# Parts of unequal size in the two top-two expert layers of a mixed network

## The diff under test

The parts are given for each layer: (12, 15, 9) chunks in m1, (9, 15, 12) in m7, (18, 18) as before in m3. Tiles, groups and counts become lists with one entry for each part; the tiles are 31, 37, 25 in m1 and 25, 37, 31 in m7, 93 as before, in 25 groups where there were 24. In m1 the second led part is judged on five convolution tiles in place of four, and ranked one step later. The paced moves are 102 in place of 96, and the paces follow from their numbers.

```diff
-PARTS = {1: 2, 2: 3}
+SHARES = {"m1": (12, 15, 9), "m3": (18, 18), "m7": (9, 15, 12)}
+TOP = {"m1": 2, "m3": 1, "m7": 2}
-TILES = {top: (top * (NTOK // PARTS[top]) + E * 127) // 128 for top in (1, 2)}
+TILES = {name: [(TOP[name] * share * 128 + E * 127) // 128 for share in shares] for name, shares in SHARES.items()}
...
-            n = b * NT // 3 + t
-            return OC * (n + 2) - 0.1 if n < NT * 2 // 3 - 1 else OC * (n + 2) + 0.2
+            n = sum(SHARES["m1"][:b]) // CH + t
+            return OC * (n + 2) - 0.1 if n < sum(SHARES["m1"][:2]) // CH - 1 else OC * (n + 2) + 0.2
...
-        following, loads = follow(Lead(judge_at, 2, (OC * 7 - 0.2, OC * 11 - 0.2), 2, END, 0, OC * 7 + 1.0, 1.3), x_ready, send_paced)
+        following, loads = follow(Lead(judge_at, 2, (OC * 7 - 0.2, OC * 12 - 0.2), 2, END, 0, OC * 7 + 1.0, 1.3), x_ready, send_paced)
...
-    expert_at = [(lead.end + 5.0 if lead else 26.0 + SENT) + tiles * COST * b for b in range(parts)]
+    expert_at = [(lead.end + 5.0 if lead else 26.0 + SENT[0]) + run_of[b] * COST for b in range(parts)]
...
-    MOVES = NP * top
-    PACED = 2 * (parts - 1) * MOVES
+    sends = [(b, n, k) for b in range(parts) for n in range(share[b]) for k in range(top)]
+    paced_sends = [move for move in sends if move[0] > 0]
+    paced_fetches = [move for move in sends if move[0] < parts - 1]
+    PACED = len(paced_sends) + len(paced_fetches)
...
     def begun(move):
 
-        half = PACED // 2
-        between = min((parts - 1) * tiles - 3, (first_move + parts * tiles - 5) // 2)
+        half, until = len(paced_sends), run_of[parts] - 5
+        between = min(run_of[parts - 1] - 3, max(tiles[0] + 3, first_move + (until - first_move) * half // PACED))
         if move < half:
             return first_move + move * (between - first_move) // half
-        return between + (move - half) * (parts * tiles - 5 - between) // half
+        return between + (move - half) * (until - between) // (PACED - half)
 
     def fetched_at(b, i):
 
         if b == parts - 1:
-            return expert_at[b] + tiles * COST + 6.0 + i * SENT / TP
-        return max(expert_at[b + 1] + 6.0, expert_at[0] + begun((parts - 1 + b) * MOVES + i * MOVES // TP) * COST) + 2.0
+            return expert_at[b] + tiles[b] * COST + 6.0 + i * SENT[b] / TP[b]
+        move = len(paced_sends) + (chunk_of[b] + i * CH) * top
+        return max(expert_at[b + 1] + 6.0, expert_at[0] + begun(move) * COST) + 2.0
```

More of the change, by code:

```diff
@@ L56 @@
 GROUP = 4
-PARTS = {1: 2, 2: 3}
+SHARES = {"m1": (12, 15, 9), "m3": (18, 18), "m7": (9, 15, 12)}
+TOP = {"m1": 2, "m3": 1, "m7": 2}
 JUDGED = C + E
-TILES = {top: (top * (NTOK // PARTS[top]) + E * 127) // 128 for top in (1, 2)}
-SLOTS = {top: -(-TILES[top] // GROUP) * GROUP for top in (1, 2)}
+TILES = {name: [(TOP[name] * share * 128 + E * 127) // 128 for share in shares] for name, shares in SHARES.items()}
+TILE_GROUPS = {name: [-(-tiles // GROUP) for tiles in of_parts] for name, of_parts in TILES.items()}
+SLOTS = max(max(of_parts) for of_parts in TILE_GROUPS.values()) * GROUP
+ROOMS = max(len(shares) for shares in SHARES.values())
 ROUND = 12582912.0
@@ L93 @@
     ("identity", 128), ("ones", 128), ("group_mean", 128),
-    ("earlier", 128), ("tile_number", SLOTS[2]), ("order", E), ("lower", E * E),
+    ("earlier", 128), ("tile_number", SLOTS), ("order", E), ("lower", E * E),
     ("same_head", 128), ("own_head", HG), ("channel_scale", 1), ("tap5", 7), ("tap3", 7),
@@ L855, in mixture @@
     G = GROUP
[L856 to L860, removed]
+    share = SHARES[name]
+    parts = len(share)
+    TP = [n // CH for n in share]
+    tiles, groups = TILES[name], TILE_GROUPS[name]
+    ran = lambda counts: [sum(counts[:b]) for b in range(len(counts) + 1)]
+    chunk_of, tile_of, run_of, group_of = ran(share), ran(TP), ran(tiles), ran(groups)
     HID = 256 if gated_unit else 512
@@ L863, in mixture @@
     OWN = w_in.shape[1] // E
-    SENT = 1.3 * NP * top
+    SENT = [1.3 * n * top for n in share]
     COST = 1.45 if gated_unit else 1.95
@@ L872, in judge_at @@
         return lead.judge_at(b, t) if b < led else from_end + 26.0 * (b - led) + t
-    judged_at = [judge_at(b, TP - 1) + 1.0 for b in range(parts)]
+    judged_at = [judge_at(b, TP[b] - 1) + 1.0 for b in range(parts)]
     rank_at = [lead.rank_at[b] if b < led else judged_at[b] + 8.0 for b in range(parts)]
@@ L877, in mixture @@
     send_gap = lead.send_gap if lead else 1.3
-    expert_at = [(lead.end + 5.0 if lead else 26.0 + SENT) + tiles * COST * b for b in range(parts)]
+    expert_at = [(lead.end + 5.0 if lead else 26.0 + SENT[0]) + run_of[b] * COST for b in range(parts)]
+    experts_end = expert_at[-1] + tiles[-1] * COST
     weights_at = [judged_at[b] + (8.5 if lead else 16.0) for b in range(parts)]
-    MOVES = NP * top
-    PACED = 2 * (parts - 1) * MOVES
+    sends = [(b, n, k) for b in range(parts) for n in range(share[b]) for k in range(top)]
+    paced_sends = [move for move in sends if move[0] > 0]
+    paced_fetches = [move for move in sends if move[0] < parts - 1]
+    PACED = len(paced_sends) + len(paced_fetches)
     first_move = lead.sends_from if lead else 0
     def begun(move):
-        half = PACED // 2
-        between = min((parts - 1) * tiles - 3, (first_move + parts * tiles - 5) // 2)
+        half, until = len(paced_sends), run_of[parts] - 5
+        between = min(run_of[parts - 1] - 3, max(tiles[0] + 3, first_move + (until - first_move) * half // PACED))
         if move < half:
             return first_move + move * (between - first_move) // half
-        return between + (move - half) * (parts * tiles - 5 - between) // half
+        return between + (move - half) * (until - between) // (PACED - half)
     def fetched_at(b, i):
         if b == parts - 1:
-            return expert_at[b] + tiles * COST + 6.0 + i * SENT / TP
-        return max(expert_at[b + 1] + 6.0, expert_at[0] + begun((parts - 1 + b) * MOVES + i * MOVES // TP) * COST) + 2.0
+            return expert_at[b] + tiles[b] * COST + 6.0 + i * SENT[b] / TP[b]
+        move = len(paced_sends) + (chunk_of[b] + i * CH) * top
+        return max(expert_at[b + 1] + 6.0, expert_at[0] + begun(move) * COST) + 2.0
     s = Stage(nc, name)
@@ L901, in mixture @@
     XIN, RING, HELD = 3, 4, 3
-    tokens = [room[:, :, :].rearrange("p r w -> p (r w)")[:, b * NP * C:(b + 1) * NP * C].rearrange("p (n c) -> p n c", c=C) for b in both]
+    tokens = [room[:, :, :].rearrange("p r w -> p (r w)")[:, chunk_of[b] * C:chunk_of[b + 1] * C].rearrange("p (n c) -> p n c", c=C) for b in both]
     rows, others, stats, total, apart, squared, var, shifted, inv_var, rstd, scale, shift = ({} for _ in range(12))
@@ L908, in allocate @@
     def allocate(b, sb):
+        NP = share[b]
         rows[b] = sb(f"{name}_rows{b}", [128, NP, JUDGED])
@@ L924, in allocate @@
         lower[b] = sb(f"{name}_lower{b}", [128, E, E])
[L925 to L928, removed]
+        past[b] = sb(f"{name}_past{b}", [1, groups[b] * G, E])
+        passed[b] = sb(f"{name}_passed{b}", [1, groups[b] * G])
+        code[b] = sb(f"{name}_code{b}", [1, groups[b]])
+        codes[b] = sb(f"{name}_codes{b}", [1, groups[b]], I32)
     def banks(for_turned, for_out):
@@ L943, in mixture @@
     stored = [s.sem(f"stored{u}") for u in range(2)]
-    fetched = [[s.sem(f"fetched{b}{i}") for i in range(TP)] for b in both]
+    fetched = [[s.sem(f"fetched{b}{i}") for i in range(TP[b])] for b in both]
     def per_token(ap):
@@ L956, in placed, with part_of @@
     def placed(b):
-        return (out[1] if apart_placed(b) else turned[0])[:, 0:(NP + 1) * E]
+        return (out[1] if apart_placed(b) else turned[0])[:, 0:(share[b] + 1) * E]
     def of_group(tensor, i):
         return tensor[i * G * 128:(i + 1) * G * 128, :].rearrange("(a p) c -> p a c", p=128)
+    def part_of(n):
+        return max(b for b in both if tile_of[b] <= n)
     def until(g):
-        return g // groups * tiles + min((g % groups + 1) * G, tiles)
+        b = max(b for b in both if group_of[b] <= g)
+        return run_of[b] + min((g - group_of[b] + 1) * G, tiles[b])
     def expert_of(engine, b):
@@ L984, in part @@
         def part(b):
-            for t in range(TP):
+            NP = share[b]
+            for t in range(TP[b]):
                 yield judge_at(b, t)
-                n = b * TP + t
+                n = tile_of[b] + t
                 if b < led:
@@ L997, in part @@
             yield rank_at[b]
-            pe.wait_ge(rows_copied, (b + 1) * TP)
+            pe.wait_ge(rows_copied, tile_of[b + 1])
             pe.wait_ge(picked[b], 1)
@@ L1007, in part @@
             load, expert = expert_of(pe, b)
-            for r in range(-2, tiles + 2):
+            for r in range(-2, tiles[b] + 2):
                 yield expert_at[b] + r * COST
-                n = b * tiles + r
-                if 0 <= r + 2 < tiles:
-                    g, a = b * groups + (r + 2) // G, (r + 2) % G
+                n = run_of[b] + r
```

(96 more changed lines are left out.)

## The program it belongs to

```python
# first token layer ("m1" in the kernel)
logits = xf @ gate_w
dispatch_w, expert_idx = jax.lax.top_k(jax.nn.softmax(logits, axis=-1), 2)
for e in range(8):
    h = jax.nn.gelu(xf @ w1[e] + b1[e], approximate=False)
    out = out + combine[:, e:e + 1] * (h @ w2[e] + b2[e])
...
# last token layer ("m7"): the same with a gated unit, the weights renormalised
gate = silu(x @ w1[e]); up = x @ w3[e]
h = gate * up * combine[:, e]
out = out + h @ w2[e]
```

## The kernel as it stood

| what | before |
|---|---|
| median of 3 runs | 1646.93 us (1646.48 to 1650.64) |
| the profiled execution's own time | 1643.27 us |
| its span | 1641.5 us |
| TensorE matmul busy | 1393.3 us (85%) |
| VectorE / ScalarE / GpSimd busy | 936.2 / 797.6 / 528.0 us |
| indirect sends (line 1285) | 180, 974 ns each |
| indirect fetches (line 1294) | 108 + 72, about 960 ns each |

### One profiled run, no edit

The page is one execution under the profiler, slowest core; times in us unless marked ns, Lnnn a source line. Parts: engine busy times, 40 slices in busy tenths (PEclk is TensorE's granted clock), DMA queues, the critical chain, the costliest instruction groups (busy, mean ns, idle before and its releaser), DMA issues. The chain is left out here.

```text
span 1641.5 us, 32527 instructions
## 1 busy us (share of the span) xinstructions
PE 1393.3 (85%) x10212; PEld 1302.1 (79%) x10212; DVE 936.2 (57%) x2527; ACT 797.6 (49%) x2316; POOL 528.0 (32%) x707
## 2 busy tenths in 40 slices
PE   3799998999997899975799998989956997269990
PEld 2799998999996799973599998879944974269980
DVE  7555466788655434544655556543337784655662
ACT  4211114444336877763444445466656643455540
POOL 2300007777415455532000000413340000547645
PEclk7899999999998999996899999989987999689995
DMA  6200000111211443410000000013313300224442
GB/s 230 64 1 1 1 8 22 27 27 27 94 46 64 167 131 109 109 55 20 0 1 1 1 1 1 30 48 101 80 42 63 63 1 23 89 83 146 136 129 73
DMA packets 102527, 95.01 MB, mean 58 GB/s; under 512 B 12616, under 2 KB 94164, under 8 KB 100960
## 3 DMA queue, kind: packets, MB, share of 16 engines
q1 hardware_dynamic: 90080, 64.27, 12.9%
q0 software_dynamic: 12288, 28.73, 6.5%
HBM read 46.42 MB, written 36.70 MB: 51 GB/s over the span
## 5 line engine op out<-in xcount | busy, mean ns | idle before, releaser
L1285 POOL DMA_INDIRECT slots<-U,m_slot_at x180 | 175.3, 974 | 359.3 <-DVE m_slot_at L1200 186.0
L1026 PE MATMUL m_pre<-m_xg,m_own 128*128 128x128 f32 x1888 | 254.9, 279 | 17.2 <-ACT m_h L1116 9.4
L1026 PEld LDWEIGHTS m_pre<-m_xg,m_own 128*128 128x128 f32 x1888 | 233.9, 195 | 21.0 <-issue 19.3
L1116 ACT ACTIVATE m_h<-m_pre,m_own 128x128 f32<-128x128 f32 x572 | 163.7, 373 | 60.9 <-PE m_pre L1026 60.7
L1643 PE MATMUL at_mixed<-at_v,at_probs 128*128 128x130 f32 x1296 | 178.3, 277 | 3.1 <-DVE at_normed L1741 2.3
L1643 PEld LDWEIGHTS at_mixed<-at_v,at_probs 128*128 128x128 f32 x1296 | 173.6, 192 | 7.7 <-ACT at_probs L1705 3.6
L1705 ACT ACTIVATE at_probs<-at_scores 128x384 f32<-128x384 f32 x216 | 105.1, 490 | 145.4 <-PE at_scores L1659 144.0
L1718 DVE TENSOR_REDUCE at_peaks<-at_sampled 128x1 f32<-128x512 f32 (+1 forms) x180 | 112.9, 635 | 57.5 <-PE at_sampled L1626 57.0
L1294 POOL DMA_INDIRECT U<-results,m_slot_at x108 | 103.7, 960 | 122.4 <-DMA results<-m_y 67.0
L1038 PE MATMUL m_out<-out_a,m_h 128*128 x744 | 99.3, 277 | 0.3 <-issue 0.2
L694 ACT ACTIVATE l_probs<-l_scores 126x384 f32<-126x384 f32 x96 | 47.1, 491 | 103.3 <-PE l_scores L573 103.3
(11 more groups left out here) (399 smaller groups left out, 3492.4 us busy)
## 6 DMA issues: line engine op xcount, KB each, us to landing
m_x_in<-slots SPq DMA_DIRECT2D x62, 256.0 KB, 3.6
results<-m_y SPq DMA_DIRECT2D x62, 256.0 KB, 2.5
slots<-zeros SPq DMA_DIRECT2D x3, 2048.0 KB, 15.7
l_queries<-l_parts SPq DMA_DIRECT2D x256, 18.0 KB, 1.9
slots<-U,m_slot_at POOLq DMA_INDIRECT x180, 2.2
dc_down_high<-dc_f_high POOLq DMA_DIRECT2D x8, 312.0 KB, 5.4
dc_down_low<-dc_f_low POOLq DMA_DIRECT2D x8, 312.0 KB, 9.0
X<-in_x SPq DMA_DIRECT2D x4, 576.0 KB, 5.4
```

Source lines behind the costliest of these rows:

```text
L1026: last = pe.matmul(pre[n % 2][:, c * 128:(c + 1) * 128], own[n % RING][:, c * 128:(c + 1) * 128], xg[n % RING][:, :], start=True, stop=True)
L1116: last = act.activation(h[n % HELD][:, c * 128:(c + 1) * 128], pre[n % 2][:, c * 128:(c + 1) * 128], act_func, bias=own[n % RING][:, HID + ...
L1285: pool.indirect_dma_start(slots[b], bass.IndirectOffsetOnAxis(ap=slot_at[b][k][:, n:n + 1], axis=0), tokens[b][:, n, :], None).then_inc(la ...
```

## Expected

TensorE was taken to pace both top-two layers between their ends, GpSimd's indirect transfers to bound the ends. The sum -15.1 + 4 + 5 + 2.5 = -3.6 us gave 1643.5 us, range 1634 to 1652.

## Timing with the edit

Run time went up by 1.1%.

The kernel became slower: 1665.0 us median (1659.87 to 1666.48, 10 runs) against 1644.69 us for the kernel before (10 runs, those of the table among them); the ratio of the means is 1.0113, 95% interval 1.0100 to 1.0127. The profiled execution took 1662.26 us, its span is 1659.3 us where it was 1641.5.

The account below looks back on a forecast made before the run.

Parts of the forecast that it names:

- rival for a slower kernel: Both VectorE waits in m1 reach TensorE fully, repeat in m7, clock falls at each standstill: 1653 us; slower 0.20.
- The shorter ends: m1's end and m7's start: 18 transfers each instead of 24, saving 7.5 and 7.6 us, both on the path.
- VectorE's wait in the first layer: m1, middle part's fetches: VectorE waits some 2.5, then 5 us; buffers hide the first; 4 us charged.
- The same wait in the last layer: m7, middle part's 30 fetches: VectorE's waits repeat there, named only in the slower case, without its own size.
- second fetch: Small wait, charged together with the start of m1 at 2 to 3 us, 2.5 in the sum.
- The boundary of the first two parts in the last layer: m7: thirtieth paced send waits for 24 tiles, part 1's load behind it; about 6 us standstill, 5 more.
- The start of the first layer: Start of m1: a small wait, charged together with the second fetch at 2 to 3 us.

## Review

### Why the prediction was wrong

The main cause of the slowdown is where the use of the middle part's 30 fetches stands in the fixed programs of VectorE and TensorE. With the sizes of the change kept and only the mixing of the 15-chunk parts placed later, the kernel took 1646.14 us in place of 1665.0: 18.9 us less, where the change had cost 20.3 in all. By the traces the change saved 15.1 us at the first layer's end and the last layer's start and lost some 33 elsewhere, 18.2 of them in the tiles around VectorE's waits for those fetches.

The prediction gave 1643.5 us, within 1634 to 1652, with "faster" and "no difference" about equally likely and a chance of 0.20 for "slower". The measured 1665.0 us lies above the range. Its rival for a slower kernel had most of the mechanism: both of VectorE's waits reach TensorE, the wait is repeated in the last layer, and the clock falls at each standstill. But its 1653 us, too, was 12 us short.

- **The shorter ends: right.** Six transfers fewer at the first layer's end and at the last layer's start were to save 7.5 and 7.6 us. The traces show 28.7 against 21.2 us for the last fetches in the first layer, and 38.3 against 30.7 us from the first send to the first tile in the last layer. Both savings are real and on the path.
- **VectorE's wait in the first layer: right mechanism, wrong size. This is the step that failed most.** The prediction saw that the middle part, now ending at tile 68 of 93, could be fetched only some time later, and that VectorE would wait "some 2.5 and then 5 us". It let two tiles of buffers hide the first wait, put nothing into the sum for a lower clock, and charged 4 us. VectorE waited 4.79 and 4.96 us. That the first wait was longer than forecast goes with fetches that began later: at 684.39 us, which less the layer's delay of about 8 us at that tile is an estimated 676, not 673.8. With its wait and the mixing behind it VectorE was away from the tiles from 688.64 to 695.33 us; TensorE went on for 3.5 us of that and then idled 3.80. A single tile's output came between the two mixings, and TensorE idled 3.14 us at the second. Behind each wait it worked for some us at half the clock (granted clock 0.50 from 696 to 700 and from 705 to 707): eight matmuls took up to 2.04 us, against 1.06 undisturbed. Six tiles lost 11.5 us, 6.9 of idle time and the rest mostly slower matmuls. The Trainium skill, "TensorE: Matmul & The Clock Gate", section "HAM oscillation", tells of a loop whose waits for data are paid a second time in matmuls at the lower clock; the trace agrees, with a granted clock of 0.81 and 0.71 in the two stretches that hold the waits and 1.00 there before.
- **The same wait in the last layer: named in the rival, without a price of its own in the sum.** The sum had 2.5 us for a "second fetch" and the first layer's start together. VectorE waited 4.19 us there, and two tiles took 6.7 us more.
- **The boundary of the first two parts in the last layer: right mechanism, too small.** The last of the middle part's 30 sends is held back until TensorE has done 24 tiles, and the load that waits for this send stands right behind that tile in TensorE's order. The forecast was about 6 us of standstill, 5 more than before. The standstill came out as forecast, 6.15 us (the kernel before had waited 0.3 us there, not 1); with the slower matmuls behind it, which the sum had left out, the two tiles took 8.6 us more than before (11.5 for 2.9). With those 30 sends let go without a pace the kernel took 1656.29 us, 8.7 less.
- **The start of the first layer: underestimated.** Counted from the first send, tile 4 came 5.6 us later. With the old sizes kept in the first layer it came 0.4 us later, so the delay comes from that layer's sizes. The likely cause is ScalarE: routing 15 instead of 12 chunks for the second part keeps it busy until 522.3 us, and the next stage begins at 523.7, where it began at 518.1 before. This is read from the traces only and not shown: no kernel was run that changes it alone.

With the measured terms the sum is -15.1 + 11.5 + 8.6 + 5.6 + 6.7 = +17.3 us, beside 17.8 between the two spans; the tiles left out of it add up to nothing. With the mixing later and the sends unpaced the same sizes took 1636.15 us, 0.9941 of the kernel before (0.9922 to 0.9960): the sizes were good, the order of work around them wasn't moved along.

One reading note for such timelines: the last of the six fetches that VectorE needed ends in GpSimd's row at 690.87 + 0.94 = 691.81 us, while VectorE's wait ended at 693.44, 1.63 us later. The Trainium skill, "Perfetto Trace Analysis", section "DMA Instruction — SWDGE (GPSIMD)", says that such a row ends when the descriptors have been generated, not when the data has moved; the trace agrees.

### What to carry to other kernels

When parts change size in a statically ordered pipeline, work out anew, for each place where an engine's program waits, when the awaited transfer can start and how long it takes: here 30 fetches at 1.25 us that can't start before the part's last result is stored. A wait in the middle of a matmul stream can cost more than its idle time, when the matmuls behind it run at the lower clock (6.15 us of idle time, 8.6 us in all). A pace that spreads transfers over the tiles must end early enough for the last one, its landing and the next load.

### What the runs showed of the hardware that wasn't expected

The lower clock did not always begin inside the wait. Around the second of VectorE's two waits in the first layer TensorE's granted clock was 1.00 from 702 to 704 us, and the eight matmuls begun at 703.65, right behind 3.14 us of idle time, still took 1.19 us. From 705 to 707 us, with TensorE busy throughout, it was 0.50, and eight took 1.92; at 709.48 they took 1.06 again. After the 6.15 us at the last layer's boundary one tile took 1.91 us for its eight and a later one 1.06 again, at 1504.46.

Nor did every wait bring it. After 1.50 us of idle time for the last part's first group the granted clock stayed at 1.00 (676 to 678 us) and eight matmuls took 1.06 us. In the run with the later mixing the same wait was 3.12 us; there the clock fell to 0.50 (678 to 680 us), and eight took 1.92.

And indirect sends issued at GpSimd's full rate cost the tiles beside them nothing that could be seen (52.4 against 52.5 us to tile 10, 74.5 against 74.6 to tile 23).
